# Cosine cross-attention: probabilities turned in blocks by VectorE and moved by DMA

## The chip, the cores and the metric

One core of a Trainium2 chip runs the whole program. The metric is the device time of one execution in microseconds (us), from the first instruction to the last.

## The reference

The program is a decoder of twelve sublayers on x (4 x 256 tokens x 128) with a context of 4 x 1601 rows. The change touches the fifth, a cross-attention with normed queries and keys and 16 heads of 64:

```
xn = layer_norm(x) * g
q = xn Wq;  k, v = split(context Wkv);  one null key and value are put to each head
q = l2norm(q) * q_scale;  k = l2norm(k) * k_scale
p = softmax(8 * q k^T)           # per batch, head: 256 queries x 1602 keys
out = layer_norm((p v) Wout) * g_out
```

A softmax over keys and its product with the values do not depend on the order of the keys, as long as probabilities and values go together. All is computed in 32-bit floats.

## The kernel before

`wide_attention` (from line 2523) does projections and attention. A set s (16 of them: batch, and four heads of it) has 4 steps; a step n (64 in all) is one tile of 128 queries of a pair of heads. The 1602 keys make KC = 13 chunks of 128, the last of 66.

Each engine walks the same list, `plan`, in its order and takes the events that are its own. So the order of `plan` is the order of the queue on every engine, and an event that waits holds all that stands behind it on its engine. In a step, with h for the two heads:

- `s1` (PE, line 2718) scores of keys 0 to 1023 for both heads, 4 banks of PSUM; `s2` the other 578 keys, in the same banks. s2 waits for both `exp1`, s1 of the next step for both `exp2`.
- `max1`, `max2` (DVE, 2912 and 2915) row maxima; `exp1`, `exp2` (ACT, 2832); `factor` (ACT, 2836); `lower` (POOL, 2875) multiplies the first 1024 probabilities by the factor between the two maxima.
- `turn` (PE, 2730) turns probabilities chunk by chunk against the identity, four chunks to a bank, and DVE (2922) or ACT (2840) copies the bank to `probsT`: seven units a step, four of them copied by DVE, three by ACT.
- `pv` (PE, 2742) multiplies V by the turned probabilities, 52 matmul instructions; `take` (ACT) copies the result.

Between them lie the projections of the next set: `k`, `q`, `v` (PE, 2755 and 2764), the copies of k and q to `raw` (ACT, 2804), the squares of these (`sq`, POOL, 2862), their sums (`sum`, DVE, 2892), `root`, `scale` (POOL, 2869), `kt` and `qt` (PE, 2777) with copies to `KQ`, and once a set `invert`, `inv`, `wo`. `put(step, slot, event)` places them in seven slots of a step. Before the change the eight k and q units lie in one step, the seven v units in the next, kt and qt in the third, and the fourth has none. PE's small results use a ring of four PSUM banks (`empty`, `full`). The queue SP loads two contexts and nothing else in this stage.

The k matmul has the context's columns of one chunk as stationary operand:

```
mm = pe.matmul(out, source[:, b % 2, c * P:c * P + rows], w[:, quarter, :], ...)
```

## Time and profile before

| | |
|---|---|
| median of 3 runs | 3828.32 us (3826.05 to 3833.84) |
| profiled execution | 3846.09 us, span 3844.3 us |
| stage of `wide_attention` | about 591 to 1518 us of the span |
| first s1 of step 0 | 613.85 us |
| s1 of five steps that follow one another | 1010.39, 1025.20, 1041.27, 1054.67, 1067.04 us |

The profile gives, for each engine, instructions with start and length (timeline), groups of them by line, and busy times in any stretch. PE is the matmul engine and PEld its weight loads, which overlap it; ACT is ScalarE, POOL GpSimd. A releaser is the instruction whose end freed a waiting one. Times of one execution are to be set against that execution's 3846.09 us.

### The profile page before, as it was taken

Reading aid. Unit: us, or ns where it says so; the run is one execution under the profiler, and the core shown is the slowest. Engines: PE = TensorE matmul, PEld = TensorE weight load, DVE = VectorE, ACT = ScalarE, POOL = GpSimd, SP = SyncE. Lnnn points to the kernel's source line nnn. Section 1 sums busy time; section 2 is a strip of 40 time slices with the busy share of each in tenths; the row PEclk is TensorE's granted clock in tenths of the full one; section 3 lists DMA queues with packets and bytes.
Section 4 is the critical chain, followed back from the end, with each engine's and each line's share of the span. In section 5 each row is a group of like instructions: output and inputs, shape, how many; then the busy total and the mean of one; then the engine's idle time right before and its main releaser. Section 6 shows DMA issues by size and latency. Waiting matters only on the chain. (4 is left out here: it accounts for less than half of the span.)

```text
span 3844.3 us, 92143 instructions
## 1 busy us (share of the span) xinstructions
PE 3233.3 (84%) x38454; PEld 2276.1 (59%) x38454; DVE 2605.9 (68%) x4523; ACT 1955.7 (51%) x3506; POOL 1270.5 (33%) x836
## 2 busy tenths in 40 slices
PE   7575898999999997756559668999999987999996
PEld 4455656777777776631123345666666665667674
DVE  5424485666666666369977777888888874677773
ACT  1331344555555554359961234566566553445553
POOL 1102204555555552410021236565655541000000
PEclk9786798999999999788868889999999998889998
DMA  1023301000000000820000211121221101000000
...
DMA packets 88710, 131.15 MB, mean 34 GB/s; under 512 B 18450, under 2 KB 60106, under 8 KB 87532
## 3 DMA queue, kind: packets, MB, share of 16 engines
...
## 5 line engine op out<-in xcount | busy, mean ns | idle before, releaser
L2875 POOL TENSOR_TENSOR wide_probs<-wide_probs,wide_factor 128x1024 f32<-128x1024 f32 x128 | 239.6, 1893 | 311.0 <-ACT wide_factor L2836 311.0
L2832 ACT ACTIVATE wide_probs<-wide_ps_s,wide_nm 128x1024 f32<-128x1024 f32 (+1 forms) x256 | 237.2, 927 | 172.2 <-DVE wide_nm L2917 152.4
L2383 ACT ACTIVATE narrow_probsT<-narrow_ps 128x512 f32<-128x512 f32 (+1 forms) x448 | 220.1, 582 | 136.2 <-PE narrow_ps L2287 133.8
L2912 DVE TENSOR_REDUCE wide_nm<-wide_ps_s 128x1 f32<-128x1024 f32 x128 | 156.0, 1219 | 193.6 <-PE wide_ps_s L2718 193.6
L4024 POOL TENSOR_TENSOR local_turn<-local_turn 128x1024 f32<-128x1024 f32 x96 | 226.6, 2367 | 162.2 <-DVE local_turn L4082 161.6
L2437 DVE TENSOR_REDUCE narrow_part<-narrow_ps 128x1 f32<-128x512 f32 x384 | 242.5, 685 | 50.9 <-PE narrow_ps L2270 48.4
L3231 DVE TENSOR_TENSOR bonds_strain<-peri_in_moved 128x1568 f32<-128x1568 f32 (+15 forms) x128 | 250.4, 2042 | 0.7 <-PEq L66 0.7
L2270 PE MATMUL narrow_ps<-second_KQ 32*128 32x512 f32 x768 | 247.1, 668 | 1.1 <-ACT second_KQ L2354 1.0
L2730 PE MATMUL wide_ps<-model_ident,wide_probs 128*128 128x128 f32 (+1 forms) x1664 | 238.9, 274 | 10.8 <-DVE wide_probsT L2922 9.1
L3285 PE MATMUL bonds_ps<-bonds_act_of,bonds_out 128*32 128x400 f32 (+15 forms) x1024 | 139.5, 671 | 112.8 <-ACT bonds_act_of L3253 112.7
L2922 DVE COPY wide_probsT<-wide_ps 128x512 f32<-128x512 f32 x256 | 173.8, 687 | 85.0 <-PE wide_ps L2730 84.3
L2287 PE MATMUL narrow_ps<-narrow_Q,second_KQ 32*128 32x256 f32 (+1 forms) x1664 | 227.8, 396 | 0.0
L2718 PE MATMUL wide_ps_s<-wide_KQ 64*128 64x512 f32 (+1 forms) x1024 | 212.3, 531 | 9.3 <-ACT wide_probs L2832 8.4
L2730 PEld LDWEIGHTS wide_ps<-model_ident,wide_probs 128*128 128x128 f32 (+1 forms) x1664 | 193.3, 139 | 42.6 <-DVE wide_probsT L2922 13.6
L4033 POOL TENSOR_TENSOR local_turn<-local_turn,local_ss 128x1024 f32<-128x1024 f32 x96 | 184.1, 1918 | 84.4 <-ACT local_ss L3968 84.4
L2742 PE MATMUL wide_ps<-wide_probsT,wide_V 128*64 128x128 f32 (+1 forms) x3328 | 195.9, 275 | 0.9 <-DVE wide_probsT L2922 0.9
L3905 PE MATMUL local_ps<-e_wqkv,local_xs 128*128 128x512 f32 x384 | 189.9, 618 | 7.0 <-DVE local_xs L4056 4.3
L2287 PEld LDWEIGHTS narrow_ps<-narrow_Q,second_KQ 32*128 32x128 f32 (+1 forms) x1664 | 175.2, 182 | 25.4 <-DVE narrow_part L2437 7.7
L2742 PEld LDWEIGHTS wide_ps<-wide_probsT,wide_V 128*64 128x64 f32 (+1 forms) x3328 | 180.5, 137 | 5.4 <-DVE wide_probsT L2922 1.1
L3285 PEld LDWEIGHTS bonds_ps<-bonds_act_of,bonds_out 128*32 128x32 f32 x1024 | 32.3, 123 | 212.6 <-issue 135.6
L2718 PEld LDWEIGHTS wide_ps_s<-wide_KQ 64*128 64x128 f32 x1024 | 93.4, 187 | 94.4 <-issue 92.6
L4080 DVE TENSOR_TENSOR local_turn<-local_ps,local_table 128x1024 f32<-128x1024 f32 x96 | 117.2, 1221 | 44.6 <-ACT local_sq L3961 43.0
...
## 6 DMA issues: line engine op xcount, KB each, us to landing
...
```

The costliest lines, as they stand in the source:

```text
L2270: mm = pe.matmul(bank[:, 0:hi - lo], Qh[:, t * P:(t + 1) * P], Kh[:, lo:hi], start=True, stop=True)
L2287: mm = pe.matmul(bank[0:hi - lo, at:at + q1 - q0], KQ_of(s)[part_of(h), lo:hi], Q2[part_of(h), s % RING, q0:q1], start=True, stop=True, sk ...
L2383: act.activation(probsT[0:high, c % PROBS, h, 0:wide], bank[0:high, 0:wide], ACT.Exp).then_inc(t_taken_act.sem, 1)
L2437: dve.tensor_reduce(part[:, s % 2, t, h, piece:piece + 1], bank[:, :], AX.X, ALU.min).then_inc(s_taken.sem, 1)
L2718: mm = pe.matmul(ps_s[h][:, j * BANK:j * BANK + c1 - c0], KQ[rows, s % 2, pair, K + tile * P:K + (tile + 1) * P], KQ[rows, s % 2, pair, c0 ...
L2730: mm = pe.transpose(bank[0:high(c), j * P:(j + 1) * P], probs[:, n % 2, h, c * P:c * P + high(c)], m.ident[:, :])
L2742: mm = pe.matmul(bank[64 * h:64 * h + 64, 0:P], V[0:high(c), s % 2, c, 128 * pair + 64 * h:128 * pair + 64 * h + 64], probsT[0:high(c), n ...
L2832: act.activation(probs[:, n % 2, h, lo:hi], ps_s[h][:, 0:hi - lo], ACT.Exp, bias=nm[:, n % 2, h, 2 * half:2 * half + 1], scale=1.0, accum_ ...
L2875: pool.tensor_tensor(v, v, factor[:, n // 4 % 2, j:j + 1].broadcast_to([P, CUT]), ALU.mult).then_inc(lowered[i].sem, 1)
L3231: dve.tensor_tensor(strain[:, i % RING, v, :, :, t0:T], both[:, :, :, j + t0:j + T], both[:, :, :, PAD + t0:PAD + T], ALU.subtract).then_i ...
L3905: mm = pe.matmul(slot[:, j, :], xs[:, b, WIN + u * P:WIN + (u + 1) * P], wqkv[:, i, at + j * BANK:at + (j + 1) * BANK], start=True, stop=True)
L4024: pool.tensor_tensor(turn1[:, n % 2, j, :, :], turn1[:, n % 2, j, :, :], turn2[:, j, :, :], ALU.add)
```

## The change

In words: the stationary operand of the k matmul takes, for chunk c < 12, every fourth column of a block of 512 (offset c % 4) and not 128 columns in a row, so the columns of the scores are in another order. The turning of chunks 0 to 11 on PE and its copies go. In their place DVE turns 32 x 32 blocks of `probs` in SBUF to `crossed` (`cross1`: chunks 0 to 7, after `lower`; `cross2`: chunks 8 to 11, after `exp2`; each once per head), and SP moves each part by four transfers to `moved` (`move`), 256 KB each for the first part and 128 KB for the second. With the new order of keys the moved rows are the keys in their own order, as V has them. Chunk 12 is still turned by PE, in one unit that ACT copies.

`pv` of step n is issued in step n + 1, ahead of `s2`, with chunks 8 to 12 first. `s2` and what hangs on it (max2, exp2, factor, lower) stand in slot 2 and no more at the end of the step, `cross2` in slot 4. The projections' units are spread over all four steps (`K_AT`, `V_AT`, `KT_AT`). Tiles `crossed` have one buffer a part, `moved` two.

```
--- before.py
+++ after.py
@@ -2535,31 +2535,34 @@
     KU = (KC + 1) // 2
 
 
-    TURNS = [((0, 8), (0, 9), (0, 10), (0, 11)), ((1, 8), (1, 9), (1, 10), (1, 11)), ((0, 12), (1, 12)),
-             ((0, 0), (0, 1), (0, 2), (0, 3)), ((0, 4), (0, 5), (0, 6), (0, 7)),
-             ((1, 0), (1, 1), (1, 2), (1, 3)), ((1, 4), (1, 5), (1, 6), (1, 7))]
-    TURN_BY_DVE = (False, True, False, True, True, False, True)
+    FC = CUT // P
+    SPREAD = KC - 1
+    PARTS = [(0, FC), (FC, SPREAD)]
+    SLOTS = 7
 
     slots = {}
 
     def put(step, slot, *events):
 
         for e in events:
-            slots.setdefault(len(TURNS) * step + slot, []).append(e)
-
+            slots.setdefault(SLOTS * step + slot, []).append(e)
+
+    K_AT, V_AT, KT_AT = (0, 1, 2, 4, 5, 7, 8, 9), (10, 12, 14, 15, 18, 21, 25), (16, 17, 19, 20, 22, 23, 24, 26)
     for s in range(NS):
         a = 4 * s - 5
         making = [("k", s, u) for u in range(KU)] + [("q", s, 0)]
         for i, e in enumerate(making):
-            put(a, i, e)
-            put(a, i + 2, ("sum",) + e[1:] if e[0] == "k" else ("sum", s, 7))
-        put(a + 1, 3, ("root", s, 0))
+            put(a, K_AT[i], e)
+            put(a, K_AT[i] + 2, ("sum",) + e[1:] if e[0] == "k" else ("sum", s, 7))
+        put(a, 12, ("root", s, 0))
         for u in range(KU):
-            put(a + 1, u + 1, ("v", s, u))
+            put(a, V_AT[u], ("v", s, u))
         for u in range(8):
-            put(a + 1, 3 + u, ("scale", s, u))
+            put(a, 12 + u, ("scale", s, u))
         for u in range(8):
-            put(a + 2, 1 + u, ("kt", s, u) if u < KU else ("qt", s, 0))
+            put(a, KT_AT[u], ("kt", s, u) if u < KU else ("qt", s, 0))
+        if s % 4 == 3 and s // 4 + 2 < B:
+            put(a, V_AT[-1], ("load", s // 4 + 2, 0))
         put(a + 10, 6, ("invert", s, 0))
         put(a + 11, 3, ("inv", s, 0))
         put(a + 11, 6, ("wo", s, 0))
@@ -2569,26 +2572,31 @@
         ahead = 0 <= n + 1 < N
         if ahead:
             plan += [("s1", n + 1, 0), ("max1", n + 1, 0)]
-        for t in range(len(TURNS)):
+        for t in range(SLOTS):
             if t == 0:
-                plan += slots.get(len(TURNS) * n, [])
-            if 0 <= n < N:
-                plan.append(("turn", n, t))
+                plan += slots.get(SLOTS * n, [])
+            if t == 1 and 0 <= n < N:
+                plan.append(("turn", n, 0))
             if t:
-                plan += slots.get(len(TURNS) * n + t, [])
+                plan += slots.get(SLOTS * n + t, [])
             if ahead:
                 plan += {0: [("exp1", n + 1, 0)], 1: [("max1", n + 1, 1)], 2: [("exp1", n + 1, 1)]}.get(t, [])
-        if ahead:
-            plan.append(("s2", n + 1, 0))
-        if 0 <= n < N:
-            plan.append(("pv", n, 0))
-        if ahead:
-            plan += [(kind, n + 1, h) for h in range(2) for kind in ("max2", "exp2", "factor", "lower")]
-        if 0 <= n < N:
-            plan.append(("take", n, 0))
+            if t == 2:
+                if 0 <= n < N:
+                    plan += [("cross1", n, 0), ("cross1", n, 1), ("move", n, 0)]
+                if 0 <= n - 1 < N:
+                    plan.append(("pv", n - 1, 0))
+                if ahead:
+                    plan.append(("s2", n + 1, 0))
+                if 0 <= n - 1 < N:
+                    plan.append(("take", n - 1, 0))
+                if ahead:
+                    plan += [(kind, n + 1, h) for h in range(2) for kind in ("max2", "exp2", "factor", "lower")]
+            if t == 4 and ahead:
+                plan += [("cross2", n + 1, 0), ("cross2", n + 1, 1), ("move", n + 1, 1)]
 
     RING = 4
-    by_dve = lambda e: TURN_BY_DVE[e[2]] if e[0] == "turn" else e[0] in ("qt", "inv", "wo") or (e[0] == "v" and e[2] % 2 == 1)
+    by_dve = lambda e: e[0] in ("qt", "inv", "wo") or (e[0] == "v" and e[2] % 2 == 1)
     units = [e for e in plan if e[0] in ("turn", "k", "q", "v", "kt", "qt", "inv", "wo", "pv")]
     rank = {e: i for i, e in enumerate(units)}
     side_rank = {e: sum(by_dve(f) == by_dve(e) for f in units[:i + 1]) for i, e in enumerate(units)}
@@ -2614,7 +2622,9 @@
         V = place.sbuf("V", [P, 2, KC, 256])
         nm = place.sbuf("nm", [P, 2, 2, 3])
         probs = place.sbuf("probs", [P, 2, 2, K])
-        probsT = place.sbuf("probsT", [P, 2, 2, KC, P])
+        probsT = place.sbuf("probsT", [P, 2, 2, P])
+        crossed = [place.sbuf(f"crossed{part}", [P, 4, 2, hi - lo, 32]) for part, (lo, hi) in enumerate(PARTS)]
+        moved = [place.sbuf(f"moved{part}", [P, 2, 4, 2, hi - lo, 32]) for part, (lo, hi) in enumerate(PARTS)]
         sums = place.sbuf("sums", [P, 2, 2, 8])
         factor = place.sbuf("factor", [P, 2, 8])
         total = place.sbuf("total", [P, 8])
...
@@ -2667,18 +2679,13 @@
                 wait_taken(pe, units[rank[e] - RING])
             return ps[rank[e] % RING], made[rank[e] % RING]
 
-        def take_turn(copy, e):
-
-            kind, n, t = e
-            bank, taken = full(copy, e)
-            parts = TURNS[t]
-            if t == 2:
-                to = probsT[0:LAST, n % 2, :, KC - 1, :]
-                src = bank[0:LAST, 0:2 * P].rearrange("p (c q) -> p c q", q=P)
-            else:
-                h, c = parts[0]
-                to, src = probsT[:, n % 2, h, c:c + 4, :], bank[:, :].rearrange("p (c q) -> p c q", q=P)
-            return to, src, taken
+        def cross(dve, n, h, part):
+
+            lo, hi = PARTS[part]
+            if n:
+                dve.wait_ge(landed[part][(n - 1) % 2].sem, landed[part][(n - 1) % 2].nth(64, (n - 1) // 2))
+            dve.transpose(crossed[part][:, :, h, :, :].rearrange("p b (g q) j -> p g b (q j)", q=4),
+                          probs[:, n % 2, h, lo * P:hi * P].rearrange("p (g b q) -> p g b q", b=4, q=P)).then_inc(cross_done[part].sem, 1)
 
         def keys_of(kind, n, c):
 
@@ -2692,10 +2699,17 @@
 
         @block.sync
         def _(sp):
-            for b in range(2, B):
-
-                wait_made(sp, ("v", 4 * (b - 2) + 3, KU - 1))
-                sp.dma_start(source[:, b % 2, 0:S], m.dram["ctx_T"][b]).then_inc(source_in[b % 2].sem, 16)
+            for kind, n, i in plan:
+                if kind == "load":
+                    wait_made(sp, ("v", 4 * (n - 2) + 3, KU - 1))
+                    sp.dma_start(source[:, n % 2, 0:S], m.dram["ctx_T"][n]).then_inc(source_in[n % 2].sem, 16)
+                elif kind == "move":
+                    sp.wait_ge(cross_done[i].sem, cross_done[i].nth(2 * n + 2))
+                    if n >= 2:
+                        wait_made(sp, ("pv", n - 2, 0))
+                    for g in range(4):
+                        sp.dma_start(moved[i][:, n % 2, g].rearrange("k h c j -> k (h c j)"),
+                                     crossed[i][32 * g:32 * g + 32].rearrange("p b h c j -> p b (h c j)")).then_inc(landed[i][n % 2].sem, 16)
 
         @block.tensor
         def _(pe):
@@ -2721,13 +2735,9 @@
                                 mm.then_inc(s_made[h].sem, 1)
                 elif kind == "turn":
                     bank, full_up = empty(pe, e)
-                    for h in sorted({h for h, c in TURNS[i]}):
-                        if i < 3:
-                            pe.wait_ge(exp_done[h].sem, exp_done[h].nth(2 * n + 2))
-                        else:
-                            pe.wait_ge(lowered[h].sem, lowered[h].nth(n + 1))
-                    for j, (h, c) in enumerate(TURNS[i]):
-                        mm = pe.transpose(bank[0:high(c), j * P:(j + 1) * P], probs[:, n % 2, h, c * P:c * P + high(c)], m.ident[:, :])
+                    for h in range(2):
+                        pe.wait_ge(exp_done[h].sem, exp_done[h].nth(2 * n + 2))
+                        mm = pe.transpose(bank[0:LAST, h * P:(h + 1) * P], probs[:, n % 2, h, SPREAD * P:K], m.ident[:, :])
                     mm.then_inc(full_up.sem, 1)
                 elif kind == "pv":
                     s, pair, tile = n // 4, n % 4 // 2, n % 2
@@ -2735,12 +2745,16 @@
                         wait_taken(pe, ("v", s, KU - 1))
                         wait_taken(pe, ("v", s, KU - 2))
                     bank, full_up = empty(pe, e)
-                    wait_taken(pe, ("turn", n, 5))
-                    wait_taken(pe, ("turn", n, 6))
-                    for c in range(KC):
+                    wait_taken(pe, ("turn", n, 0))
+                    order = list(range(FC, KC)) + list(range(FC))
+                    for c in order:
+                        part = int(c >= FC)
+                        if c in (0, FC):
+                            pe.wait_ge(landed[part][n % 2].sem, landed[part][n % 2].nth(64, n // 2))
                         for h in range(2):
+                            src = moved[part][:, n % 2, :, h, c - part * FC, :] if c < SPREAD else probsT[0:LAST, n % 2, h, :]
                             mm = pe.matmul(bank[64 * h:64 * h + 64, 0:P], V[0:high(c), s % 2, c, 128 * pair + 64 * h:128 * pair + 64 * h + 64],
-                                           probsT[0:high(c), n % 2, h, c, :], start=(c == 0), stop=(c == KC - 1), skip_group_check=True)
+                                           src, start=(c == order[0]), stop=(c == order[-1]), skip_group_check=True)
                     mm.then_inc(full_up.sem, 1)
                 elif kind in ("k", "v"):
                     s, b, quarter = n, n // 4, n % 4
@@ -2750,9 +2764,12 @@
                     w = wk if kind == "k" else wv
                     for j, c in enumerate(chunks(i)):
                         rows = keys_of(kind, n, c)
+                        keys = slice(c * P, c * P + rows)
+                        if kind == "k" and c < SPREAD:
+                            keys = slice(c // 4 * BANK + c % 4, (c // 4 + 1) * BANK, 4)
                         out = bank[0:rows, j * 256:(j + 1) * 256]
                         ends = c == KC - 1 and rows == LAST
-                        mm = pe.matmul(out, source[:, b % 2, c * P:c * P + rows], w[:, quarter, :], start=True, stop=not ends, skip_group_check=True)
+                        mm = pe.matmul(out, source[:, b % 2, keys], w[:, quarter, :], start=True, stop=not ends, skip_group_check=True)
                         if ends:
                             mm = pe.matmul(out, m.ident[64:66, 0:rows], null[64:66, int(kind == "v"), :], start=False, stop=True,
                                            skip_group_check=True)
@@ -2835,9 +2852,12 @@
                     j = n % 4 * 2 + i
                     act.activation(factor[:, n // 4 % 2, j:j + 1], nm[:, n % 2, i, 0:1], ACT.Exp, bias=nm[:, n % 2, i, 2:3], scale=-1.0)\
                        .then_inc(factor_ready.sem, 1)
-                elif kind == "turn" and not by_dve(e):
-                    to, src, taken = take_turn(act, e)
-                    act.activation(to, src, ACT.Copy).then_inc(taken.sem, 1)
+                elif kind == "turn":
+                    bank, taken = full(act, e)
+                    if n >= 2:
+                        wait_made(act, ("pv", n - 2, 0))
+                    act.activation(probsT[0:LAST, n % 2, :, :], bank[0:LAST, 0:2 * P].rearrange("p (h q) -> p h q", q=P), ACT.Copy)\
+                       .then_inc(taken.sem, 1)
                 elif kind == "take":
                     bank, taken = full(act, ("pv", n, 0))
                     if n % 4 == 0 and n >= 8:
@@ -2915,11 +2935,12 @@
                     dve.tensor_reduce(nm[:, n % 2, i, 1:2], ps_s[i][:, 0:K - CUT], AX.X, ALU.max, negate=True)
                     dve.drain()
                     dve.tensor_tensor(nm[:, n % 2, i, 2:3], nm[:, n % 2, i, 0:1], nm[:, n % 2, i, 1:2], ALU.min).then_inc(max_ready[i].sem, 1)
-                elif kind == "turn" and by_dve(e):
-                    if i == 1 and n >= 2:
-                        wait_made(dve, ("pv", n - 2, 0))
-                    to, src, taken = take_turn(dve, e)
-                    dve.tensor_copy(to, src).then_inc(taken.sem, 1)
+                elif kind == "cross1":
+                    dve.wait_ge(lowered[i].sem, lowered[i].nth(n + 1))
+                    cross(dve, n, i, 0)
+                elif kind == "cross2":
+                    dve.wait_ge(exp_done[i].sem, exp_done[i].nth(2 * n + 2))
+                    cross(dve, n, i, 1)
                 elif kind == "invert":
                     dve.wait_ge(factor_ready.sem, factor_ready.nth(8 * n + 8))
                     dve.wait_ge(exp_done[0].sem, exp_done[0].nth(8 * n + 8))
```

## Rows read from the trace of the kernel before

**Rows 1.** Windows, four steps in turn: stretch, length, busy time (count) per engine, clock, DMA

```profile
1010.39:1025.20 14.81, 14.81 (x122) 11.60 (x121) 9.83 (x15) 9.26 (x22) 10.48 (x10) 1.00 0.01 2
1025.20:1041.27 16.07, 15.62 (x124) 12.10 (x123) 10.27 (x17) 8.41 (x21) 8.82 (x8) 1.00 0.00 1
1041.27:1054.67 13.40, 12.62 (x123) 9.96 (x121) 7.56 (x14) 9.13 (x22) 7.33 (x7) 1.00 0.01 1
1054.67:1067.04 12.37, 11.70 (x114) 9.02 (x113) 8.26 (x13) 6.15 (x16) 3.74 (x3) 1.00 0.00 1
```

**Rows 2.** Groups by line and shape, 760 to 1400 us (45.5 steps): count | busy, mean ns | idle before

```profile
L2730 PE MATMUL wide_ps<-model_ident,wide_probs 128*128 128x128 f32 x1097 | 156.6, 274 | 7.0 <-DVE wide_probsT L2922 7.0
...
L2922 DVE COPY wide_probsT<-wide_ps 128x512 f32<-128x512 f32 x181 | 123.5, 688 | 62.3 <-PE wide_ps L2730 61.8
...
L2912 DVE TENSOR_REDUCE wide_nm<-wide_ps_s 128x1 f32<-128x1024 f32 x92 | 112.2, 1219 | 138.5 <-PE wide_ps_s L2718 138.5
...
L2862 POOL TENSOR_TENSOR wide_sq<-wide_raw 128x512 f32<-128x512 f32 x77 | 79.4, 1040 | 35.2 <-ACT wide_raw L2804 35.2
...
L2840 ACT ACTIVATE wide_probsT<-wide_ps 128x512 f32<-128x512 f32 x91 | 54.3, 597 | 2.6 <-PE wide_ps L2730 1.9
...
L2892 DVE TENSOR_REDUCE wide_ss<-wide_sq 128x8 f32<-128x512 f32 x77 | 52.1, 677 | 3.4 <-POOL wide_sq L2862 3.4
...
L2755 PEld LDWEIGHTS wide_ps<-e_wk,e_source 128*128 128x128 f32 x264 | 45.0, 190 | 11.7 <-issue 8.3
...
L2933 DVE COPY wide_inverse<-wide_total 128x512 f32<-128x512 f32 x12 | 5.1, 428 | 1.2 <-issue 0.4
```

**Rows 3.** Timeline from step start 1010.39 to the next, 1025.20: start, us, engine, operation

```profile
1016.53 1.03 PE L2755 MATMUL wide_ps<-e_wk,e_source 128*128 128x256 f32 x4
...
1017.40 0.60 PE L2730 MATMUL wide_ps<-model_ident,wide_probs 128*128 128x128 f32 x4
...
1017.83 1.03 PE L2755 MATMUL wide_ps<-e_wk,e_source 128*128 128x256 f32 x4
...
1020.96 1.30 PE L2718 MATMUL wide_ps_s<-wide_KQ 64*128 64x512 f32 x8
...
1022.19 3.06 PE L2742 MATMUL wide_ps<-wide_probsT,wide_V 128*64 128x128 f32 x52
...
1022.29 0.76 DVE L2915 TENSOR_REDUCE wide_nm<-wide_ps_s 128x1 f32<-128x578 f32 x1 [0.37 <-PE wide_ps_s L2718]
...
1024.41 3.74 POOL L2875 TENSOR_TENSOR wide_probs<-wide_probs,wide_factor 128x1024 f32<-128x1024 f32 x2 [1.93 <-ACT wide_factor L2836]
...
1025.20 1.99 PE L2718 MATMUL wide_ps_s<-wide_KQ 64*128 64x512 f32 x8
```

**Rows 4.** Timeline of a step without projections, 1463.72 to 1474.28

```profile
1468.71 1.12 ACT L2832 ACTIVATE wide_probs<-wide_ps_s,wide_nm 128x1024 f32<-128x1024 f32 x1 [0.26 <-DVE wide_nm L2912]
...
1470.06 1.30 PE L2718 MATMUL wide_ps_s<-wide_KQ 64*128 64x512 f32 x8 [0.90 <-ACT wide_probs L2832]
```

**Rows 5.** Windows view, two stretches in which DMA moves data within SBUF

```profile
23.00:34.00 11.00, 11.00 (x27) 4.89 (x26) 4.08 (x7) 1.79 (x3) 1.04 (x1) 1.00 0.69 178
...
2328.00:2329.00 1.00, 0.88 (x7) 0.88 (x8) 0.00 (x0) 0.00 (x0) 1.00 (x2) 0.84 0.66 141
```

**Rows 6.** Line view, DVE work on SBUF elsewhere: duration ns min/median/max

```profile
L4117 DVE COPY local_shifted<-layers_Z x24: 290/980/2035, 2375.7 to 3177.2; 64x255 f32<-64x255 f32 x24
...
L4095 DVE TENSOR_REDUCE local_top<-local_masked x48: 1219/1220/1222, 2326.7 to 3151.4; 128x16 f32<-128x1024 f32 x48
...
L3564 DVE TENSOR_REDUCE gather_stat<-peri_logits x8: 1797/1876/1932, 1977.1 to 2059.4; 128x16 f32<-128x1024 f32 x8
```

**Rows 7.** Windows view around the first step: PE idles, then runs

```profile
622.00:627.00 5.00, 1.04 (x10) 0.58 (x7) 3.03 (x6) 2.32 (x8) 3.81 (x5) 0.84 0.00 0
627.00:632.00 5.00, 5.00 (x12) 2.26 (x13) 1.38 (x2) 0.00 (x0) 2.79 (x2) 0.50 0.01 3
```

2 lines of the change are left out of this document (added).

## The prediction

> **What bounds the kernel now.** The page puts the stage of `wide_attention` at 591 to 1518 us. I read first the windows of four steps in turn, one of each kind [rows 1]: 14.81, 16.07, 13.40 and 12.37 us, together 56.65 (the s1 of 1010.39 to that of 1067.04). PE is busy 54.75 us of them, at full clock; DVE 35.9, ACT 33.0, POOL 30.4. The reader is to see that PE sets the pace in the first two steps, those with projections, and less so in the last. Then the timeline of one step [rows 3]. It has two halves. From s2 (1020.96) to the next s1 (1025.20) are 4.24 us: scores, two max2, two exp2, one after the other. PE fills that time with pv (3.06), so two things end together there. From s1 to s2 PE does units: four chunks turned take 0.43 us (1017.40 to 1017.83), a k or v unit 0.87 (1016.53 to 1017.40), s1 1.9.
>
> **What goes.** Of seven turn units six go: 6 x 0.43 = 2.6 us of PE per step, 165 over 64 steps. That would be the gain if PE set every instant. DVE loses four copies of 0.688, ACT two of 0.597 [rows 2].
>
> **What comes.** DVE gets four block transposes a step, two of 1024 elements and two of 512. The trace has none. Below: a copy within SBUF, 0.428 for 512 [rows 2], so about 0.43 and 0.75. Above: a reduction that reads SBUF with a step, 1.876 for 1024 [rows 6], so 1.88 and 0.96. I take the rate of the plain 1024 reductions, 1.22 [rows 2, 6], and 0.69 for 512: 3.8 us a step, since one element after the other is what DVE does wherever it cannot use two ports. SP gets eight transfers, 1.57 MB a step. SBUF to SBUF, DMA moved 178 GB/s at 0.69 busy and, in 2 KB pieces, 141 at 0.66 [rows 5], so 214 to 258 when full: 6.1 to 7.3 us of a step. The first part (1.05 MB) starts some 8.3 us after s1, lands 5 to 6 us later, and pv and the next cross1 want it 16 us or more after that s1. It is hidden, with 2 to 3 us to spare. The waits added on DVE (for `landed`) have max2 behind them, those on SP nothing but transfers.
>
> **The new step, walked.** The second half keeps its 4.24 us: pv has left it, but the chain of max2 and exp2 has not become shorter, so PE will idle there. The first half is now s1, three projection units, the small turn (0.25) and pv. By the slots there are four kinds:
>
> A (k0 k1 k2, later k3 k4): PE needs 1.9 + 3 x 0.87 + 0.25 + 3.06 = 7.8. The chain (s1 2.0, two maxima of 1.22, and 1.35 from exp1 to s2 [rows 4]) is ready earlier. 7.8 + 4.24 = 12.1.
>
> B (k5 k6 q, later v0 v1): PE alone 7.4. But here a new wait bites. `lower` now stands in slot 2, ahead of k3's square in slot 4 on POOL's queue, and DVE's sum of k3 in slot 6 is ahead of the next max1. POOL starts the two `lower` 3.45 us after s2 and takes 3.74 (1024.41 against 1020.96 [rows 3]), then the square 1.04, then the sum 0.68 [rows 2]: max1 starts 9.0 us after s2, not 6.25. So B begins its maxima at 4.7; two of 1.22 with the sum of k4 between end at 7.85; ACT, with exp1 of the other head and three copies behind it, is free at 8.2; s2 at 9.55. With 0.15 for cross1 before max2: 9.55 + 4.4 = 13.9.
>
> C (v2 v3 kt0, later kt1 v4 kt2 kt3): kt0 waits for `scale`, queued behind `lower`, ready at 4.0; with 0.43 and pv, s2 at 7.5; 11.75 in all.
>
> D (v5 kt4 kt5, later kt6 inv v6 qt wo): kt5 the same, 7.5; wo waits for DVE's division, queued behind max2, 0.35; 12.1.
>
> Sum 49.85 for 56.65, 6.8 us per four steps. DVE has 24.9 left of its 35.9, plus 15.3: 40 of 50, no bound. Fifteen such groups: 102 us. At the end of the stage the last pv waits for a transfer: 1.2 for the second cross1 after the last `lower`, 5.5 for landing, less 1.7 for two turns and a copy that went, less 1.2 for the five chunks of pv done early: 4 us more. The four steps without projections lose nothing that counts. **Net 98 us.** The profiled execution of 3846.1 would be 3748; against the median of 3828.3, 3730.
>
> The k matmul's stationary operand gets a step of four elements. Now a load takes 0.190 [rows 2] and one comes per 0.22 us of matmul (four in 0.87), beside it. I cost it at nothing, as part of the 0.19 is fixed; a DVE read with a step took 1.54 times a plain one (1.876 for 1.220 [rows 6]), and all of it here would make 0.29 for 0.22, about 13 us over the stage. Bounds 0 and 13 us.
>
> The Trainium skill speaks against this edit ("SBUF — State Buffer", section "Door 1: The DMA port swizzle"): SBUF is read by lines of 16 bytes, and an access that crosses to a new line pays. Every element of the new k operand is on a line of its own, so by that rule the loads slow down; by the 1.54 of the DVE row the total would be 3743, and hidden it would be 3730. No row shows a weight load with a step.
>
> **Rivals.**
>
> *Slow transposes, still faster.* At 1.88 and 0.96 the second cross1 ends after max2 is due: B 1.4 late and its end 0.5, C 1.0, D 0.4, so 3.3 a group: 3730 + 50 = 3780. From 2.5 us per 1024 (31.7 us for 16 transposes beside 24.9 of other work) DVE alone fills 56.65 and the gain is gone.
>
> *Slower: DVE waits for POOL.* A copy of 255 columns within SBUF took 290 ns alone and up to 2035 where POOL was at work, median 980; a reduction of SBUF beside POOL stayed at 1219 to 1222 [rows 6]. If a block transpose is like the copy, each cross2 of the second head waits for a `lower` of 1.9, each cross1 for squares or scales of 1.04. Walked through the same four steps: A 0.3 and 1.2, B 2.4, C 4.2, D 1.2: 9.3 a group against 6.8 won. 15 x 2.5 = 38 over, with the end's 4: 3870. It decides from 6.5 us of waiting in four steps. For it: both operands are in SBUF, and lower runs just then. Against: the transpose takes its elements one by one, as the reduction does. By the Trainium skill ("SBUF — State Buffer", section "SBUF: two separate sides") the pair of ports shared with GpSimd is an exclusive lock that a two-port VectorE operation holds for all its length, which the copy's row bears out; a transpose that uses one port gives 3730, one that uses two 3870.
>
> *DMA becomes the bound.* 14.16 us is a step now; 1.57 MB in that is 111 GB/s. At half of 214 a step lasts 14.7 and the total 3865. Against: [rows 5].
>
> *The clock falls.* In B PE idles some 2.1 us before s2 and 1.3 after its units. In the trace it idled 4 us of the stretch from 622 to 627, and the next 5 us were at 0.50, the lower level of 1.2 GHz [rows 7]; a step with 0.8 us of idle PE stayed at 1.00 [rows 1]. Once a group, 5 us at half speed cost 2.5: 3767.
>
> *It does less than the order says.* If the wait for k3's square did not bite, B is 2.1 shorter: 3698.
>
> **Chances.** Forecast 0.52; slow transposes 0.15; fallen clock 0.08; k loads that show (3743 or somewhat more) 0.05; the better case 0.04; DVE behind POOL 0.10; DMA 0.06. The first five are faster by over 0.2%, which is about what a measurement of this kernel can tell from no change; 0.03 of them I put within it, where two costs meet. Faster 0.81, same 0.03, slower 0.16. The range takes in the cases from 3698 to 3780 and the uncertainty of each: 3690 to 3805. Outside lie the two slower ones.
>
> **What the profile would show.** The groups of turn instructions down to 2 a step; block transposes of 1.22 and 0.69 us, the same with and without POOL beside them; k loads at 0.19; s2 to s1 at 4.24 us, with PE idle in it; first halves of 7.8, 9.5, 7.5, 7.5 us; in one step of four a wait of DVE for POOL's square of nearly 3 us; DMA busy about half the time, and no wait for `landed`. The forecast is wrong where a cross1 ends later than max2's scores are made, where a wait for a transfer appears on DVE or PE, or where the granted clock is below 1.00 within the stage.

## The result, and the profile after

The changed kernel takes **3798.31 us**, median of 12 runs (3786.12 to 3819.87), the kernel before 3832.31 in the same comparison: ratio **0.991**, 95% interval 0.989 to 0.993. That is 34 us where 98 were forecast: the time lies inside the forecast's range of 3690 to 3805 us, near its upper end, but only a third of the gain came. The profiled execution has a span of 3795.6 us. Outside this stage two executions differ by up to some 30 us without a cause in the code (the stage starts at 603.0 us after and at 591.4 before), so what follows goes by the stage itself: from the first k matmul to the last addition to `Y` 926.9 us before and 897.4 after, 29.5 less.

The windows of four steps, one of each kind (A, B, C, D), and of the A that follows, in the kernel after (length, busy time and count of PE, PEld, DVE, ACT, POOL, clock, DMA's share, GB/s):

```profile
1004.01:1016.58 12.57, 11.80 (x90) 9.31 (x91) 8.49 (x12) 6.18 (x16) 5.25 (x5) 1.00 0.66 169
1016.58:1030.10 13.52, 10.95 (x89) 7.97 (x89) 10.57 (x17) 6.98 (x19) 8.35 (x8) 1.00 0.43 100
1030.10:1042.72 12.62, 11.34 (x99) 8.30 (x99) 11.21 (x15) 6.73 (x19) 8.79 (x8) 1.00 0.60 132
1042.72:1057.58 14.86, 11.43 (x102) 8.39 (x103) 13.39 (x19) 8.15 (x21) 8.06 (x7) 1.00 0.54 135
1057.58:1071.67 14.09, 13.32 (x90) 9.75 (x91) 8.50 (x12) 6.18 (x16) 5.26 (x5) 0.88 0.42 94
```

These answer to [rows 1]. PE was 54.75 us busy in 56.65 and is 45.5 in the first four lines' 53.57: the turns have gone, and most of what they freed has become idle time. D, the shortest step before (12.37), is now the longest, 14.86, and DVE is busy 13.39 of it; the groups below show that some of its operations there last far longer than their size asks. The last line is an A like the first, but at a clock of 0.88 and 1.5 us longer.

The groups by line and shape of the kernel after, 760 to 1360 us (44.4 steps), where something changed (count | busy, mean ns | idle before it, and what ended that):

```profile
L2687 DVE STREAM_TRANSPOSE wide_crossed<-wide_probs 128x1024 f32<-128x1024 f32 x89 | 104.9, 1215 | 0.0
...
L2772 PEld LDWEIGHTS wide_ps<-e_wk,e_source 128*128 128x128 f32 x264 | 65.1, 326 | 20.4 <-issue 19.5
...
L2687 DVE STREAM_TRANSPOSE wide_crossed<-wide_probs 128x512 f32<-128x512 f32 x88 | 58.3, 691 | 2.1 <-ACT wide_probs L2849 2.1
L2912 DVE TENSOR_REDUCE wide_ss<-wide_sq 128x8 f32<-128x512 f32 x77 | 51.3, 678 | 36.2 <-POOL wide_sq L2882 36.2
L2772 PEld LDWEIGHTS wide_ps<-e_wv,e_source 128*128 128x128 f32 x268 | 46.4, 190 | 21.5 <-issue 10.6 <-ACT wide_KQ L2833 6.1
...
L2916 DVE TENSOR_SCALAR wide_ss<-wide_ss 128x64 f32<-128x64 f32 x12 | 21.2, 1768 | 1.1
L2950 DVE TENSOR_TENSOR wide_total<-wide_total,wide_sums 128x8 f32<-128x8 f32 x11 | 19.6, 1778 | 0.8
L2740 PE MATMUL wide_ps<-model_ident,wide_probs 128*66 128x128 f32 x90 | 17.2, 273 | 0.0
...
L2954 DVE COPY wide_inverse<-wide_total 128x512 f32<-128x512 f32 x11 | 10.0, 911 | 0.8
...
L2948 DVE TENSOR_TENSOR wide_total<-wide_sums,wide_factor 128x8 f32<-128x8 f32 x11 | 6.6, 599 | 0.0
...
L2952 DVE RECIPROCAL wide_total<-wide_total 128x8 f32<-128x8 f32 x11 | 2.2, 202 | 0.8
```

Against [rows 2]: the turns are down to two matmuls a step (x90), the block transposes take 1.215 and 0.691 us, the k loads 0.326 instead of 0.190 (the v loads beside them still 0.190), and the copy into `inverse` 0.911 instead of 0.428. Most striking is an addition of 8 columns, 1.778 us, while the reciprocal of the same 8 columns takes 0.202.

The next table splits each step in two: the first half goes from its s1 to its s2, the second from there to the next s1. It gives first + second half in us, the mean of 12 groups of four (s1 of step 8 to s1 of step 56), worked out from the starts of s1 and s2 in the timelines. "Slow A" counts the steps A of 12 whose first half is over 1.2 us longer than the rest (by 1.5 to 1.9 us). The first two lines are the kernels before and after; the others are the experiments below:

| kernel | A | B | C | D | four | slow A | stage |
|---|---|---|---|---|---|---|---|
| before | 10.58 + 4.24 | 11.79 + 4.24 | 9.12 + 4.30 | 8.13 + 4.24 | 56.65 | 0 | 926.9 |
| forecast | 7.8 + 4.24 | 9.55 + 4.4 | 7.5 + 4.25 | 7.5 + 4.6 | 49.85 | 0 | |
| after | 8.87 + 4.27 | 9.28 + 4.21 | 8.37 + 4.24 | 9.08 + 5.78 | 54.10 | 4 | 897.4 |
| e1_kt_order | 8.34 + 4.27 | 9.28 + 4.30 | 8.29 + 4.25 | 9.08 + 5.78 | 53.58 | 3 | 892.4 |
| e2_qt_early | 8.34 + 4.27 | 9.28 + 4.21 | 8.37 + 4.25 | 9.08 + 5.04 | 52.84 | 0 | 881.6 |
| e3_invert_moved | 8.71 + 4.24 | 9.30 + 4.21 | 8.37 + 4.27 | 7.56 + 5.81 | 52.49 | 3 | 874.9 |
| e4_sum_late | 8.71 + 4.27 | 8.16 + 4.28 | 8.37 + 4.25 | 9.08 + 5.78 | 52.91 | 3 | 883.9 |
| e6_root_pool | 8.86 + 4.27 | 9.30 + 4.24 | 8.66 + 4.24 | 9.08 + 5.78 | 54.42 | 4 | 906.6 |
| e7_kt_later | 8.34 + 4.27 | 9.27 + 4.21 | 7.84 + 4.21 | 9.33 + 5.96 | 53.43 | 0 | 888.0 |
| dma2 | 8.80 + 4.27 | 12.60 + 4.74 | 10.17 + 4.32 | 12.62 + 6.33 | 63.84 | 3 | 1068.1 |
| all5 | 9.16 + 4.24 | 8.18 + 4.28 | 8.37 + 4.27 | 7.56 + 4.77 | 50.83 | 9 | 849.9 |
| all6 | 8.60 + 4.27 | 8.18 + 4.28 | 7.40 + 4.22 | 7.07 + 5.25 | 49.28 | 5 | 828.6 |
| all7 | 8.74 + 4.27 | 8.16 + 4.28 | 7.43 + 4.22 | 7.07 + 5.29 | 49.47 | 6 | 836.9 |
| all8 | 7.92 + 4.27 | 8.18 + 4.28 | 7.45 + 4.22 | 7.07 + 4.63 | 48.02 | 0 | 812.2 |
| all9 | 7.92 + 4.27 | 8.15 + 4.28 | 7.42 + 4.22 | 7.08 + 4.28 | 47.63 | 0 | 808.3 |

So 4.25 us of the 6.8 forecast per group are missing: A 1.1, C 0.9, D 2.8, less 0.5 won in B. Over 15 groups that is 64 us, and the end of the stage (below) adds 6: together about the 68.5 us between the 98 forecast and the 29.5 measured.

The change does two things at once: it replaces the turns, and it spreads the projections and moves `s2` and `pv`. No run did one without the other, so what each of them gave is not shown. The experiments below ask only what holds the kernel after back.

D shows most of it. The timeline of the kernel after, from the end of C to D's s2 (start, us, engine, operation):

```profile
988.36 3.75 POOL L2895 TENSOR_TENSOR wide_probs<-wide_probs,wide_factor 128x1024 f32<-128x1024 f32 x2 [3.08 <-ACT wide_factor L2853]
...
989.15 1.99 PE L2732 MATMUL wide_ps_s<-wide_KQ 64*128 64x512 f32 x8 [0.62 <-ACT wide_probs L2849]
...
989.67 0.60 DVE L2948 TENSOR_TENSOR wide_total<-wide_sums,wide_factor 128x8 f32<-128x8 f32 x1
...
990.35 1.78 DVE L2950 TENSOR_TENSOR wide_total<-wide_total,wide_sums 128x8 f32<-128x8 f32 x1
...
992.06 2.79 POOL L2889 TENSOR_TENSOR wide_raw<-wide_raw,wide_rn 128x512 f32<-128x512 f32 x3
...
992.47 0.91 DVE L2954 COPY wide_inverse<-wide_total 128x512 f32<-128x512 f32 x1
...
993.31 1.21 DVE L2932 TENSOR_REDUCE wide_nm<-wide_ps_s 128x1 f32<-128x1024 f32 x1
...
998.23 1.30 PE L2732 MATMUL wide_ps_s<-wide_KQ 64*128 64x512 f32 x8
...
1001.37 0.69 DVE L2959 TENSOR_TENSOR wide_divided<-wide_ps,wide_OT 128x512 f32<-128x512 f32 x1
...
1001.98 1.29 DVE L2687 STREAM_TRANSPOSE wide_crossed<-wide_probs 128x512 f32<-128x512 f32 x2
...
1002.21 1.13 PE L2807 MATMUL wide_ps<-e_wo,wide_divided 128*128 128x128 f32 x8 [1.10 <-DVE wide_divided L2959]
...
1003.20 0.71 DVE L2926 TENSOR_SCALAR wide_KQ<-wide_ps,e_gains 128x512 f32<-128x512 f32 x1
```

The two lowers on POOL end near 990.23 and at 992.11. DVE's first small product ends at 990.27, its addition at 992.13: each ends when the POOL operation beside it does. The copy to `inverse`, 0.91 us for 0.43, ends at 993.38, 0.3 us after the first scale; the reciprocal in front of it (L2952) does not wait. The last `invert` of this kernel, at 1485.8 us where POOL is idle, takes 0.125, 0.166, 0.203 and 0.427 us. The first max1 of D starts 4.2 us after s1, where its scores are there after 2.0 (s1 lasts 1.99). Further down the qt copy (L2926) stands behind two transposes and ends at 1003.91; the next s1, which waits for it, starts at 1004.01.

### The profile page after: what moved, and what is told of

Same layout as the page of the kernel before. It is cut to its first block and busy times, and to the rows that moved or that the text cites. A ratio compares the mean times of both kernels' runs of the same rounds, so it can differ in the third digit from the quotient of the medians.

```text
span 3795.6 us, 89447 instructions
## 1 busy us (share of the span) xinstructions
PE 3090.0 (81%) x36918; PEld 2138.9 (56%) x36918; DVE 2721.1 (72%) x4523; ACT 1878.2 (49%) x3378; POOL 1272.3 (34%) x836
## 5 line engine op out<-in xcount | busy, mean ns | idle before, releaser
L2732 PE MATMUL wide_ps_s<-wide_KQ 64*128 64x512 f32 (+1 forms) x1024 | 221.0, 548 | 85.3 <-ACT wide_probs L2849 72.6
L2687 DVE STREAM_TRANSPOSE wide_crossed<-wide_probs 128x512 f32<-128x512 f32 (+1 forms) x256 | 236.1, 954 | 7.8 <-DMA wide_moved<-wide_crossed 4.0
L2756 PE MATMUL wide_ps<-wide_moved,wide_V 128*64 128x128 f32 x3072 | 195.9, 277 | 27.8 <-DVE wide_V L2922 19.0
L2756 PEld LDWEIGHTS wide_ps<-wide_moved,wide_V 128*64 128x64 f32 x3072 | 171.2, 138 | 43.5 <-DVE wide_V L2922 22.3
L2882 POOL TENSOR_TENSOR wide_sq<-wide_raw 128x512 f32<-128x512 f32 (+2 forms) x128 | 123.6, 986 | 89.2 <-ACT wide_raw L2821 89.2
L2309 PE MATMUL narrow_ps_o<-narrow_probsT,narrow_V 128*32 128x256 f32 (+2 forms) x2176 | 142.4, 389 | 3.3 <-ACT narrow_OTx L2389 2.2
```

What stands on the lines that cost most here:

```text
L2687: dve.transpose(crossed[part][:, :, h, :, :].rearrange("p b (g q) j -> p g b (q j)", q=4), probs[:, n % 2, h, lo * P:hi * P].rearrange("p ...
L2732: mm = pe.matmul(ps_s[h][:, j * BANK:j * BANK + c1 - c0], KQ[rows, s % 2, pair, K + tile * P:K + (tile + 1) * P], KQ[rows, s % 2, pair, c0 ...
L2756: mm = pe.matmul(bank[64 * h:64 * h + 64, 0:P], V[0:high(c), s % 2, c, 128 * pair + 64 * h:128 * pair + 64 * h + 64], src, start=(c == ord ...
```

## The experiments

**e1_kt_order.** The stepped read leaves PE's load and goes into ScalarE's read of PSUM:

```diff
-                        if kind == "k" and c < SPREAD:
-                            keys = slice(c // 4 * BANK + c % 4, (c // 4 + 1) * BANK, 4)
...
+                        to = KQ[:, n % 2, :, g * BANK:(g + 1) * BANK].rearrange("p a (m r) -> p a m r", m=4)[:, :, :, 32 * c0:32 * c0 + 64]
+                        src = bank[:, :].rearrange("p (a r m) -> p a m r", a=2, m=4)
```

> The k matmul reads its keys in their natural order again, and ScalarE's copy of each kt unit puts them in the changed order (it reads PSUM with a step of four and writes runs of 64), so the result is the same. Theory: the step in the stationary operand made the k loads slow (mean 0.326 us in the changed kernel against 0.190 before), and a k unit lasts 1.07 us and not 0.87. Then loads return to 0.19, units to 0.87, the first half of step A (three k units) falls from 8.34 to 7.75 us, the other halves stay, and 15 groups give 9 us: 3789 for 3798. Rival, my forecast: the loads are hidden, 3798 again. Second rival: ScalarE's copy with a step is slower than 0.59 us, kt is late for s1, and the time is 3798 or more.

Measured 3798.54 us, ratio to before 0.9906 (0.9875 to 0.9938). Its groups, 760 to 1360 us, show the load back at 0.190 and the copy with a step at the time of a plain one:

```profile
L2770 PEld LDWEIGHTS wide_ps<-e_wk,e_source 128*128 128x128 f32 x264 | 46.7, 190 | 24.1 <-issue 18.8
...
L2838 ACT ACTIVATE wide_KQ<-wide_ps 128x512 f32<-128x512 f32 x71 | 39.5, 597 | 0.0
```

ScalarE's plain copy of this size takes 0.597 us in the kernel after as well. A's undisturbed first half falls from 8.33 to 7.92 (7.75 were expected), 0.41 x 15 = 6 us for the 9 expected; the stage is 5.0 shorter. The loads do show, but this is too little to be seen in the total.

**e2_qt_early.**

```diff
-    K_AT, V_AT, KT_AT = (0, 1, 2, 4, 5, 7, 8, 9), (10, 12, 14, 15, 18, 21, 25), (16, 17, 19, 20, 22, 23, 24, 26)
+    K_AT, V_AT, KT_AT = (0, 1, 2, 4, 5, 7, 8, 9), (10, 12, 14, 15, 18, 21, 25), (16, 17, 19, 20, 22, 23, 26, 24)
```

> The qt unit changes places with kt6: it is issued two slots earlier (slot 3 of step D), so that VectorE's copy of it stands before the two transposes and not behind them. Theory: the second half of step D lasts 5.78 us in the changed kernel, not 4.24, because the next s1 waits for that copy (it ends at 1003.91, s1 starts at 1004.01). With the copy early, what is late next is the wo unit, which ends at 1003.34: second half 5.1, 0.67 x 15 = 10 us, and up to 8 us more if the clock no longer falls in the s1 behind it (five of 15 steps A lasted 1.5 to 1.7 us longer). 3780 to 3788. Rival: the copy only ended last by chance, the transposes now end late and make the next max1 late: 3798.

3788.90 us, ratio 0.9866 (0.983 to 0.9903). D's second half is 5.04 (5.1 expected), and no slow A is left (the kernel after has four, not the five that the expectation counted). The stage is 15.8 us shorter. That the qt copy ended last was no chance.

**e3_invert_moved.** `invert` goes from slot 6 of C to A, behind the two long transposes:

```diff
-        put(a + 10, 6, ("invert", s, 0))
...
+                if n % 4 == 3 and 0 <= n // 4 < NS:
+                    plan.append(("invert", n // 4, 0))
```

> The four small instructions of invert move from the last slot of step C, where GpSimd is in its two lowers, to step A, behind the two long transposes, where the trace shows GpSimd idle. Theory: beside a GpSimd operation they wait for its end (0.60, 1.78 and 0.91 us in place of 0.16, 0.17 and 0.43), which puts the first max1 of D 2.0 us late and D's first half at 9.08. Alone they take 0.15, 0.17, 0.2 and 0.43; D's first half falls to 7.5 to 8.0, the units that PE has; 1.1 to 1.6 x 15 = 16 to 24 us: 3774 to 3782. Rival: they are slow for their own sake (wait for the factor, or the forms as such), then they stay at 0.6 to 1.8 in the new place and step A pays what D wins: 3798.

3785.90 us, ratio 0.9844 (0.9799 to 0.9889): a little above the 3782 expected, but the stage is 22.5 us shorter, inside the 16 to 24. The groups of its four instructions, 760 to 1360 us:

```profile
L2955 DVE COPY wide_inverse<-wide_total 128x512 f32<-128x512 f32 x11 | 4.7, 427 | 0.8
L2953 DVE RECIPROCAL wide_total<-wide_total 128x8 f32<-128x8 f32 x11 | 2.2, 203 | 0.8
L2951 DVE TENSOR_TENSOR wide_total<-wide_total,wide_sums 128x8 f32<-128x8 f32 x11 | 1.8, 168 | 0.8
L2949 DVE TENSOR_TENSOR wide_total<-wide_sums,wide_factor 128x8 f32<-128x8 f32 x11 | 1.4, 125 | 0.0
```

The same operations take 0.125, 0.168 and 0.427 us where POOL is idle. D's first half is 7.56, the 7.5 of the walk.

**e4_sum_late.**

```diff
-            put(a, K_AT[i] + 2, ("sum",) + e[1:] if e[0] == "k" else ("sum", s, 7))
+            put(a, K_AT[i] + 2 + int(i == 3), ("sum",) + e[1:] if e[0] == "k" else ("sum", s, 7))
```

> VectorE's sum of k3's squares comes one slot later, behind the first max1 of step B. Theory (the step of my forecast that named this wait): in B the first max1 waits behind that sum, which waits for GpSimd's square behind two lowers; max1 starts 4.6 us after s1. With the sum later it starts 1.3 after s1, B's first half falls from 9.30 to the 7.6 to 8.0 that PE's own work gives: 1.3 to 1.7 x 15 = 20 to 25 us: 3773 to 3778. Rival: the square is late for the k4 and k5 that follow too (three buffers), so the wait moves to the second max1, and B stays above 8.8: 3791 or more.

3789.40 us, ratio 0.987 (0.9833 to 0.9907), for the 3773 to 3778 expected; stage 13.5 us shorter. B's first half is 8.16: 1.12 of the 1.3 to 1.7 us expected. The expectation let max1 start 1.3 us after s1, but the scores take 2.0, and there it starts. The wait of DVE is real, as the timeline of B in the kernel after shows:

```profile
1015.79 3.75 POOL L2895 TENSOR_TENSOR wide_probs<-wide_probs,wide_factor 128x1024 f32<-128x1024 f32 x2 [3.97 <-ACT wide_factor L2853]
...
1019.50 3.04 POOL L2882 TENSOR_TENSOR wide_sq<-wide_raw 128x512 f32<-128x512 f32 x3
...
1020.57 0.69 DVE L2912 TENSOR_REDUCE wide_ss<-wide_sq 128x8 f32<-128x512 f32 x1 [2.60 <-POOL wide_sq L2882]
...
1021.17 1.21 DVE L2932 TENSOR_REDUCE wide_nm<-wide_ps_s 128x1 f32<-128x1024 f32 x1
```

In e4 this wait of 2.60 us is gone, but part of it comes back in front of the second max1: DVE waits 0.78 and 0.31 us for two later squares there, and that max1 starts 5.6 us after s1 (6.3 in the kernel after). So the rival was right in part.

**e6_root_pool and e7_kt_later** ask what ends C's first half. In e6 root's clamp (`tensor_scalar` of `ss`) is a `pool.` instruction instead of a `dve.` one, in e7 `KT_AT` is (17, 19, 20, 22, 23, 24, 25, 26).

> One look at the steps. The changed kernel, root's clamp on GpSimd alone. Theory: VectorE's clamp of 1.77 us in the last slot of B is the port's wait, so without it C's first max1 comes 2.2 us earlier; but kt0 stands in front of pv on PE and waits for scale, which starts after the same lowers, so C's first half stays at 8.2 to 8.4 and nothing is won. Rival: the late max1 is what ends C's first half; then it falls below 8.0.

> One look at the steps. The changed kernel with the kt units one place later, so that kt0 stands behind s2 and not in front of pv; the clamp stays on VectorE. Theory: PE no longer waits 0.7 us for the scale and does 0.43 less before s2, so C's end is set by the second max1, which the clamp makes late: exp1 ends 7.9 us after s1, C's first half falls from 8.37 to 7.9 to 8.0, half of what both edits gave together (7.38 in all6). D's second half grows from 5.78 by at most the 0.4 of the unit that moved. Rival: the late max1 alone decides, C stays at 8.3.

One execution each: 3806.95 and 3802.53 us. The timeline of a step C in the kernel after (s1 at 1030.10) shows both waits, and the last line the clamp's group in the kernel before, 760 to 1400 us:

```profile
1031.31 1.80 DVE L2916 TENSOR_SCALAR wide_ss<-wide_ss 128x64 f32<-128x64 f32 x1
...
1033.80 5.05 POOL L2889 TENSOR_TENSOR wide_raw<-wide_raw,wide_rn 128x512 f32<-128x512 f32 x5 [0.74 <-ACT wide_rn L2841]
...
1034.89 0.66 PE L2794 MATMUL wide_ps<-model_ident,wide_raw 128*128 128x128 f32 x4 [0.66 <-POOL wide_raw L2889]
```

```profile
L2896 DVE TENSOR_SCALAR wide_ss<-wide_ss 128x64 f32<-128x64 f32 x11 | 2.2, 196 | 1.0
```

In e6 C's first half does not fall but grows, 8.66 for 8.37 (8.2 to 8.4 expected); the clamp, 0.363 us on GpSimd, now stands behind the lowers and ahead of the scale. In e7 it is 7.84, and D's second half grows by 0.18 (its first half is 9.33 in the mean, since two of 12 lasted 1.4 to 1.6 longer, at a clock of 0.84 and 0.85). So PE's wait for the scale in front of pv ended C, and the late max1 is the next in line: with both gone (all6) C is 7.40.

**dma2.**

```diff
-                    for g in range(4):
-                        sp.dma_start(moved[i][:, n % 2, g].rearrange("k h c j -> k (h c j)"),
+                    for to, g in [(to, g) for g in range(4) for to in ((moved[0], spare) if i == 0 else (moved[1],))]:
+                        sp.dma_start(to[:, n % 2 * int(to is not spare), g].rearrange("k h c j -> k (h c j)"),
```

> The changed kernel with each of the four larger transfers of a step issued a second time, into a spare tile that nobody reads: 2.6 MB a step for 1.57. Theory: the transfers are hidden with room (a landing is wanted some 8 us after the next s1); at 214 to 258 GB/s 2.6 MB take 10.2 to 12.2 us of a step of 13.5, so DMA's share rises from 0.5 to about 0.8, the steps keep their 54.1 us per four, and only the end pays, 4 to 8 us: 3800 to 3808. Rival (DMA bounds the kernel already, or nearly): four steps grow by a quarter or more of the added 1.05 MB x 4, 57 us or more, and the time is 3840 or more.

3972.91 us, ratio 1.0352 (1.0319 to 1.0384): the rival's side, and far over. The window from 1000 to 1200 us of this kernel, and the first waits for DMA in its list, 760 to 1400 us (us in total, times, longest):

```profile
1000.00:1200.00 200.00, 156.22 (x1190) 114.34 (x1188) 137.92 (x188) 87.01 (x216) 94.55 (x74) 0.94 0.77 168
```

```profile
PEld wide_ps L2758 <- DMA wide_spare<-wide_crossed: 82.3, 36, 4.6
...
DVE wide_crossed L2689 <- DMA wide_spare<-wide_crossed: 66.2, 38, 3.1
```

DMA is not full (0.77). What binds is a loop: `crossed` is a single buffer, so the transposes of a step wait until the transfers of the step before have landed, and those start only after its transposes. In the kernel after that loop is 2.4 + 7.7 us (transposes end at 1475.8, landed at 1483.5) against a step of 13.5, so there were some 3.4 us to spare. In dma2 the transposes of one step end at 1032.8 and the last transfer from their buffer lands at 1046.2: the loop is 2.4 + 13.3 = 15.7 us, about the mean step of 15.96, which is 2.4 longer than before (63.84 - 54.10 over four). My expectation had compared bandwidth with the step, and not the loop. Two things stay open: whether the DMA engines or the issues on SP, which come one after the other, take the 13.3 us, and how much of the 2.4 goes to the lower clock of this window (0.94, for 0.99 in the kernel after).

**all5 to all9** are the repairs together. all5 is e1 to e4 and `wo` at (a + 12, 3); all6 adds e6's clamp and the kt units at (17, 19, 20, 22, 23, 25, 26), qt at 24; all7 moves `invert` to D behind the long transposes, `inv` to (a + 12, 3) and `wo` to (a + 13, 3). all8 and all9 are all6 and all7 with

```diff
-                    if n % 4 == 0 and kind == "s1":
-                        wait_taken(pe, ("kt", s, KU - 1))
+                    if n % 4 == 0:
+                        wait_taken(pe, ("kt", s, CUT // (2 * P) - 1 if kind == "s1" else KU - 1))
```

> The four edits together (keys ordered by ScalarE's kt copy, qt early, invert in step A, sum of k3 a slot later), and the wo unit moved from the last slot of step D to slot 3 of the next step A, where PE has room. Theory: the four losses lie one behind the other in time, each in another half step, so their gains add: A 7.9 + 4.25, B 7.8 + 4.25, C 8.4 + 4.25, D 7.6 + 4.3 = 48.8 for 54.1 us per four steps, 15 groups: 80 us, 3718. Rival: they share one slack, or wo makes A's second half longer (PE 4.2 of 4.24 us there); then four steps stay above 50.5 and the time is 3745 or more.

3754.72 us, ratio 0.9786 (0.9757 to 0.9816), for the 3718 expected. C and D's first half are as added up, B's is the 8.18 of e4 and not 7.8, nine of 12 steps A are slow, and D's second half is 4.77 for 4.3: 50.83, beyond the bound that the rival had, for other reasons than its own (A's second half has not grown).

> As the one before, and root's clamp of 128x64 goes from VectorE to GpSimd, while the kt units come later by one place (kt0 behind s2). Theory: the clamp on VectorE beside the lowers lasted 1.77 us for 0.2 and put the first max1 of C 2.2 us late, and kt0 waited 0.7 us for the scale behind it; without both, C's first half falls from 8.4 to about 7.5: 13 us more, 3705. Rival: PE's own work is the bound of C (its second half then grows past 4.24 by what its first half loses): 3718.

3734.63 us, ratio 0.9738 (0.9712 to 0.9764), for the 3705 expected, which built on all5's 3718. C's first half is 7.40 and its second unchanged, as forecast; but D's second half rose to 5.25.

> As all6, with invert behind the long transposes of step D, inv in slot 3 of the next A and wo in slot 3 of the next B. Theory: in all6 step D's second half still lasts 5.25, since kt6 needs the bank that VectorE's division frees, and seven of 15 steps A behind it show s1 at the lower clock, 1.6 us longer. With nothing of wo and inv in D its second half is 4.3, PE idles less, and the clock stays at 1.00: four steps 47.7 for 49.3, 15 groups 24 us: 3711. Rival: B's second half (PE 4.1 of 4.24) and A's pay it back, and the total stays within 5 us of all6, 3735.

3742.76 us, ratio 0.9738 (0.9711 to 0.9766). The expectation of 3711 was wrong: D's second half is 5.29 (5.25 in all6) with `inv` and `wo` gone from it. Its timeline shows another owner: s1 waits for ScalarE's copy of kt6, behind two exp2, though s1 does not read those keys:

```profile
977.72 0.73 ACT L2854 ACTIVATE wide_probs<-wide_ps_s,wide_nm 128x578 f32<-128x578 f32 x1
...
978.88 0.75 ACT L2839 ACTIVATE wide_KQ<-wide_ps 128x512 f32<-128x512 f32 x2
...
979.69 1.99 PE L2733 MATMUL wide_ps_s<-wide_KQ 64*128 64x512 f32 x8 [2.37 <-ACT wide_KQ L2839]
```

> As all6, and s1 of a new set waits for the copies of kt0 to kt3 alone, whose keys it reads; s2 waits for the rest. Theory: in all6 and all7 step D's second half ended 1.0 us late with ScalarE's copy of kt6, which stands behind two exp2 and which s1 does not read. Then D's second half is 4.3 us for 5.25, 15 us; and if the lower clock of A's s1 comes from PE's idle time in front of it, part of the seven slow steps A (1.6 us each) goes too, up to 11 us more: 3709 to 3720. Rival: kt6 itself waits for a bank behind the division and holds s1 in PE's own queue, then D stays above 4.8 and the time is 3727 or more.

> As all7, with the same shorter wait of s1. Theory: here nothing on PE stands in kt6's way, so D's second half falls from 5.25 to 4.24; PE's idle time in front of A's s1, 2.4 us in all7, becomes 1.4, and the slow steps A (seven of 13) become fewer. Four steps 47.8 to 48.4 for 49.5: 3712 to 3725. Rival: the clock still falls behind these 1.4 us, then A stays at a mean of 8.7.

3715.11 us, ratio 0.9686 (0.9655 to 0.9718), and 3713.59, ratio 0.9684 (0.9654 to 0.9714), both inside what was expected. **Both beat both kernels**: the stage of all9 is 89 us shorter than after. D's second half is 4.28 in all9 and 4.63 in all8, where `inv` is still in it. No A is slow. The windows of four steps of all9, from B to A:

```profile
966.03:978.50 12.47, 11.67 (x97) 8.61 (x97) 11.14 (x18) 6.97 (x19) 8.30 (x8) 1.00 0.45 109
978.50:990.09 11.59, 10.76 (x95) 7.97 (x95) 10.00 (x15) 6.19 (x18) 9.12 (x9) 1.00 0.65 147
990.09:1001.40 11.31, 9.94 (x95) 7.44 (x95) 9.44 (x16) 7.67 (x20) 6.32 (x6) 1.00 0.65 146
1001.40:1013.55 12.15, 11.53 (x94) 8.45 (x95) 8.93 (x13) 7.12 (x20) 6.81 (x6) 1.00 0.57 134
```

DVE is busy 9.44 us in D (the third line) for 13.39 in the kernel after. Of the 3.95 less, 2.6 are the three small operations at their own length (0.60, 1.78 and 0.91 us back to 0.13, 0.17 and 0.43), and 1.1 the division and the addition to `Y`, which moved to other steps.

## Why the prediction was right or wrong

The direction was right and the forecast gain was about three times the measured one. No single error made that: the forecast missed in A, C, D and at the end, and won 0.5 us a group back in B. Two of the signs of being wrong that it named came too, a granted clock below 1.00 in the stage and waits for transfers, these at its end alone.

**Direction, turns, transposes: right.** Six turn units are gone; the transposes take 1.215 and 0.691 us against 1.22 and 0.69; the longest is 1.245 us, and those beside POOL are no slower. That rate was an estimate by likeness to the reductions, between bounds of 0.75 and 1.88 us, and it held. The rivals of slow or waiting transposes are out.

**Transfers hidden: right in the steady steps.** DVE waits for a landing twice in the whole stage, 4.0 us together, and PE three times, all of them after 1461 us, where no projections are left. The slack of 2 to 3 us was about the 3.4 of the loop under dma2, though the 5 to 6 us to land were 7.7.

**The end: mis-sized.** From the last s1 to the end of the stage are 22.8 us before and 33.0 after: 10 more, not 4. Two terms failed. My sum took 5.5 us for the last landing, and it comes 7.3 us after the transposes (1485.9 to 1493.2). And without projections the loop of the single `crossed` binds, which the sum had left out: the last transposes wait for the transfers of the step before, and pv for two landings. Timeline of the kernel after:

```profile
1483.50 4.30 PE L2756 MATMUL wide_ps<-wide_moved,wide_V 128*64 128x128 f32 x48 [1.85 <-DMA wide_moved<-wide_crossed]
1483.55 2.37 DVE L2687 STREAM_TRANSPOSE wide_crossed<-wide_probs 128x1024 f32<-128x1024 f32 x2 [2.84 <-DMA wide_moved<-wide_crossed]
...
1493.25 3.68 PE L2756 MATMUL wide_ps<-wide_moved,wide_V 128*64 128x128 f32 x32 [5.03 <-DMA wide_moved<-wide_crossed]
```

**"The second half keeps its 4.24": right in A, B, C, wrong in D** (5.78, where 4.6 was forecast). I charged D 0.35 us for the division ahead of `wo`, but did not walk the qt copy, which the two new transposes in slot 4 push behind s1's other conditions (e2: 0.74 us). What else was late there was `wo`, and then s1's wait for kt6, whose keys it does not read (all7 to all9, that wait alone: 5.29 to 4.28).

**A, 7.8: 8.33 undisturbed, 8.87 with the slow ones.** The step "I cost it at nothing" for the k loads failed. They went from 0.190 to 0.326 us, 1.72 times and not the 1.54 of the DVE row, more than the 0.22 of a matmul; a k unit lasts 1.07 us (8 matmuls of two units in 2.13), not 0.87. Over the stage that is about 6 us (e1), inside the bounds of 0 to 13. So of the 0.53 us by which an undisturbed A is over, e1 gives back 0.41; another 0.54 of A's miss is the clock (below). The Trainium skill's rule of 16-byte lines ("SBUF — State Buffer", section "Door 1: The DMA port swizzle") had said which way; the trace agrees with it.

**B, 9.55 by the wait for k3's square: right**, 9.28, with the wait at 2.60 us where it was named, and e4 takes 1.12 us of B away. The rival without this wait had put it at 2.1.

**C, 7.5: 8.37.** "Ready at 4.0" was too early: kt0 starts 4.8 us after s1 (1034.89 against 1030.10), since the scale in front of it waits for root's clamp, 1.80 us beside a lower, and two ScalarE steps. The clamp also holds up max1 (e6, e7, all6).

**D, 7.5: 9.08. The largest miss.** The failed step is a term that the walk does not have: the four instructions of `invert` were left at what they had been, 0.95 us of work in slot 6 of C. In the kernel after they take 3.5 us. Their slot number is the same, but its time is not: before, slots 3 to 6 came ahead of s2, where POOL is idle, and now they come behind it, beside `lower`. e3 shows that this place alone costs 1.5 us in four steps. Together with D's second half it is 2.8 of the missing 4.25. The rival "DVE waits for POOL" was right as a mechanism and aimed at the wrong instructions: the transposes do not wait, four other operations do. The Trainium skill has such a wait for VectorE operations with two SBUF inputs beside a GpSimd operation that reads SBUF ("SBUF — State Buffer", section "SBUF: two separate sides"), and the trace agrees: the addition takes 1.778 us beside the lower, 0.168 without. I had applied the rule to what the change adds, and not to what it moves.

**The clock falls: right as a rival, but in A, not in B.** It had a chance of 0.08 and a cost of 2.5 us in every group; it came in one group of three and cost 1.6. The windows view of the kernel after, D's second half and what follows:

```profile
1051.80:1057.58 5.78, 4.01 (x29) 3.00 (x29) 4.53 (x10) 2.63 (x9) 2.36 (x2) 1.00 0.67 136
1057.58:1061.00 3.42, 3.42 (x9) 1.19 (x9) 0.46 (x2) 0.00 (x0) 1.39 (x1) 0.56 0.79 217
```

PE was idle 1.77 of 5.78 us and then ran at 0.56, near the lower level of 1.2 GHz, for 3.42 us, as in [rows 7]. This happens in four A of 12. By the windows of each kernel, the same half had 1.11 us of idle PE in e2 and none of its A was slow, 1.74 in all6 (five), 1.89 in all5 (nine), 2.4 in all7 (six), 1.4 in all9 (none). That the idle time in front causes it is what the order of events suggests, and is not shown: in the kernel after the same 1.77 us stand in front of all 12, and eight keep the full clock; no run varied it alone. Nor is it A's alone: two first halves of D in e7 (0.84, 0.85) and two second halves of B in e1 (0.66, 0.64) were slow as well. So a part of each difference between two stages above, up to 1.6 us for each slow A, is this and not the edit.
